# Eight gather buffers in the join of layer 0, and a wait for all gathers ahead of its arithmetic

**Trace summary.** One profiled execution on the slowest core, in us unless ns is written; L12 is line 12 of the kernel. 1 busy time (PEld: TensorE's weight loads), 2 busy tenths in 40 slices (PEclk: granted clock), 3 DMA queues, 4 the chain that ended last, 5 costly groups with the idle time before them and its releaser, 6 DMA issues. The chain is left out here.

```text
span 2968.6 us, 44710 instructions
## 1 busy us (share of the span) xinstructions
PE 2240.1 (75%) x15735; PEld 1468.9 (49%) x15735; DVE 1825.5 (61%) x3632; ACT 1168.6 (39%) x2599; POOL 995.7 (34%) x1222
## 2 busy tenths in 40 slices
PE   5488887999999999976456424659977765759990
PEld 3244443555555555544345323437866652538880
DVE  8788885766766676637333244979466668953333
ACT  3366664655655565543012132431011114633330
POOL 4512210555555555525712372000000004752330
PEclk8699998999999999985578755875576667769995
DMA  3311213724413400001145442233422102224543
GB/s 115 96 23 44 44 23 111 195 94 160 146 47 100 160 5 1 1 1 33 52 142 171 124 99 60 83 96 126 124 58 44 43 1 49 47 70 164 181 160 90
DMA packets 216752, 251.09 MB, mean 85 GB/s; under 512 B 63062, under 2 KB 197370, under 8 KB 215194
## 3 DMA queue, kind: packets, MB, share of 16 engines
q1 hardware_dynamic: 193658, 211.95, 24.8%
q0 software_dynamic: 14432, 32.17, 3.4%
q10 hardware_dynamic: 8448, 4.20, 0.6%
HBM read 193.03 MB, written 125.41 MB: 107 GB/s over the span
## 5 line engine op out<-in xcount | busy, mean ns | idle before, releaser
L1005 ACT ACTIVATE a_p<-a_s_ps,a_nmax 128x512 f32<-128x512 f32 (+3 forms) x512 | 266.8, 546 | 98.6 <-DVE a_nmax L919 98.6
L919 DVE TENSOR_REDUCE a_nmax<-a_s_ps 128x2 f32<-128x1024 f32 (+3 forms) x256 | 204.8, 821 | 138.5 <-PE a_s_ps L820 133.6
L977 POOL TENSOR_SCALAR a_p<-a_p,a_rden 128x512 f32<-128x512 f32 (+3 forms) x512 | 262.6, 531 | 14.1 <-DVE a_rden L926 14.0
L597 DVE TENSOR_REDUCE a_shift<-a_s_ps 128x2 f32<-128x1024 f32 (+3 forms) x256 | 202.1, 819 | 52.6 <-PE a_s_ps L504 50.6
L1016 ACT COPY a_e<-a_pt_ps 128x1024 f32<-128x1024 f32 (+3 forms) x256 | 174.5, 713 | 112.4 <-PE a_pt_ps L833 112.4
L833 PEld LDWEIGHTS a_pt_ps<-ident,a_p 128*128 128x128 f32 x1280 | 147.7, 141 | 126.9 <-issue 67.8
L662 ACT ACTIVATE a_e<-a_s_ps 128x1024 f32<-128x1024 f32 (+1 forms) x192 | 166.0, 884 | 108.1 <-PE a_s_ps L504 108.0
L815 PE MATMUL a_s_ps<-a_kT,a_qT 64*128 64x512 f32 (+3 forms) x1024 | 191.2, 469 | 7.0 <-ACT a_p L1005 2.4
L833 PE MATMUL a_pt_ps<-ident,a_p 128*128 128x128 f32 x1280 | 174.4, 276 | 17.3 <-ACT a_e L1016 17.3
L2850 DVE TENSOR_TENSOR f_act<-f_silu,f_gu 128x256 f32<-128x256 f32 x156 | 65.6, 421 | 167.3 <-ACT f_silu L2829 167.0
L847 PE MATMUL a_y_ps<-a_e,a_v 128*64 128x512 f32 (+3 forms) x1024 | 155.6, 447 | 9.2 <-DVE acc L938 4.7
(11 more groups left out here) (479 smaller groups left out, 5332.7 us busy)
## 6 DMA issues: line engine op xcount, KB each, us to landing
f_w<-in_wgud SPq DMA_DIRECT2D x39, 768.0 KB, 4.4
l_band<-in_fir_long SPq DMA_DIRECT2D x16, 768.0 KB
x_w<-in_w SPq DMA_DIRECT2D x78, 128.5 KB, 2.2
x_xr<-x_d SPq DMA_DIRECT2D x78, 128.0 KB, 2.2
y_d<-x_yr POOLq DMA_DIRECT2D x78, 128.0 KB, 2.3
parts_d<-p_parts SPq DMA_DIRECT2D x16, 384.0 KB, 2.5
a_qs<-parts_d SPq DMA_DIRECT2D x96, 64.0 KB
a_ks<-parts_d SPq DMA_DIRECT2D x96, 64.0 KB
```

The lines of the kernel that those rows point to most:

```text
L597: last = nc.vector.tensor_reduce(shift[n % 2][:, i, :], bank_of("q", g)[:, :, c:c + (i + 1) * P], AX.X, ALU.max, negate=True)
L919: last = nc.vector.tensor_reduce(nmax[g % 4][:, 2 * at:2 * at + 2], s_ps[g % 2][:, :, c:c + width(i)], AX.X, ALU.max, negate=True)
L977: last = nc.gpsimd.tensor_scalar(piece, piece, rden[g % 4][:, 2 * at + h:2 * at + h + 1], 1.0, ALU.mult, ALU.mult)
L1005: last = nc.scalar.activation(p[g % 4][:, h, c:c + width(i)], s_ps[g % 2][:, h, c:c + width(i)], ACT.Exp, bias=nmax[g % 4][:, col], accum_ ...
```

**Timings so far.**

- time, median of 3 runs: 2965.21 us (2964.17 to 2972.26)
- the profiled execution's own time: 2970.35 us
- its span: 2968.6 us
- mean granted TensorE clock: 0.817
- the join's first gather issued: 1688.5 us
- the join's last gather issued: 1807.7 us
- its 96 gathers on GpSimd: 940 / 944 / 1073 ns (min / median / max)
- the next stage's first load issued: 1826.60 us

**Task.**

```python
x = L0_attn_x                                  # (8, 512, 128)
xn = _layernorm(x, axis=-1)
s = _L0_attn_ref(xn, wq, wk, wv, wo)           # its last step: attn @ wo.T
g = _silu(_L0_ffn_ref(xn, ...))                # shared + routed (top 3 of 31 experts) + residuals
x = x + s * g
xn = _layernorm(x, axis=-1)                    # what layer 1 begins with
```

**Change tried.** The gather buffers become eight, one for each sequence, so that GpSimd never waits for one to come free. Ahead of the first `mixed`, VectorE waits on the semaphores of all eight buffers, each for its 12 gathers.

```diff
--- before.py
+++ after.py
@@ join0
-        Y = 4
+        Y = B
         yg = [sb(f"yg{i}", [P, NB, TOPK, P]) for i in range(Y)]
...
+            for b in range(B):
+                v.wait_ge(yg_in[b], 16 * TOPK * NB)
             mixed(0)
             for b in range(B):
                 v.wait_ge(g_ready, b + 1)
```

**Forecast.** The prediction took the gathers to set the join's pace, with seven sequences' work falling behind them after the wait: 2965.2 + 52.6 - 1 = 3016.8 us. It predicted 3017 us, range 3008 to 3023 us.

**Outcome.** New time over old: 1.0172, so slower.

| | before | after |
|---|---|---|
| time, median of 8 runs each | 2968.51 us | 3019.96 us |
| ratio, 95% interval | | 1.0172 (1.016 to 1.0184) |
| span of the profiled execution | 2968.6 us | 3019.1 us |
| first gather issued | 1688.5 us | 1687.6 us |
| last gather issued | 1807.7 us | 1806.4 us |

The kernel is 51.45 us slower by the medians. The two profiled spans differ by 50.5 us, and the table divides it: -0.9 us ahead of the join (1687.6 against 1688.5), +51.6 us in it (1877.26 - 1687.6 = 189.7 against 1826.60 - 1688.5 = 138.1), -0.2 us behind it. So the whole loss lies in the join.

The account below looks back on a forecast made before the run.

Parts of the forecast that it names:

- What bounds the join: In the join, gathers set the pace at 15.06 us a sequence, while VectorE needs only 7.6 us of it.
- The buffers: Four extra gather buffers in the join remove nothing; the last gather should land at about 1810 us again.
- The main cause: In the join, the wait puts seven sequences' work behind the last gathers; `mixed(7)` starts some 52.6 us later than 1810.17.
- The sum: In the join, about 7.1 us to the first variance plus six rounds at 7.6 us, 45.5 us: some 52.6 us.
- What might lengthen a round: In the join, ScalarE's Silu table or the normalized rows' store could add a few tenths per round, at most some 4 us.
- What might come back: TensorE's clock might be at its upper level when the next stage starts, saving up to 8 us; 1 us taken off.
- The way to another outcome: Join gathers alone run over 50 us faster, giving about 2965 us; chance within 0.3% 0.02, faster by over 0.3% 0.01.

**Why the prediction was right, and which of its terms were off.**

**What bounds the join.** The forecast was that GpSimd's gathers set the pace, 15.06 us a sequence, and that VectorE needs only half of it. That held. Without the wait the join took 138.1 us with four buffers and 138.5 us with eight.

**The buffers.** They were said to remove nothing, since a buffer always came free in time. With the eight buffers alone the kernel took 2970.53 us against 2970.01 us before (ratio 1.0004, 0.9995 to 1.0014).

**The main cause.** The wait for all gathers puts the arithmetic of seven sequences behind the last gather, where it had been hidden under the gathers. After the last gather the kernel before had one sequence left to do; the changed one has eight. The last `mixed` begins 51.94 us after the first (1809.23 to 1861.17), the join grew by 51.6 us, and the kernel by 51.45 us. The dose confirms it: with the wait cut to six of the eight sequences the kernel took 2991.08 us (21.1 more), with the wait for four 2970.39 us (no more). That isn't in proportion to the time for which VectorE is held, but follows the later of two times: gathers in at 121.7 us, or VectorE's start + 52 us. VectorE has 121.7 - 52 = about 70 us to spare at the start, and the first four sequences are in at 61.4.

**The sum.** 52.6 us were forecast for seven steps, 7.1 + 45.5. They measured 7.03 + 6 x 7.49 = 51.9. This term was some 0.7 us too large, and most of it lies in the round: it was taken up to the end of the variance (1795.11 to 1802.69, 7.58 us), while in the changed kernel the next `mixed` starts 0.09 us before the variance ends (1846.20 against 1846.12 + 0.17). The gathers were not what lengthened it. From the start of `mixed` to the start of the variance it was 7.41 us under the gathers, in the trace before, and 7.40 us in the last sequence there, behind them; and with the wait for four sequences the rounds took 7.49 us with gathers beside them. The step behind the last `mixed` was 0.3 us shorter than before (16.1 us to the next stage's first load against 16.4), as VectorE waited 1.13 us for the store of the normalized rows and not 1.48.

**What might lengthen a round.** Neither ScalarE's table of Silu nor the store of the normalized rows did: in the steady round the table was loaded 0.28 us before `mixed` ended (1849.41 against 1849.69), and VectorE had no idle time. The Trainium skill, page "ScalarE: Activation LUTs", section "What ACT_TABLE_LOAD costs", gives 1283 ns for the load and about 1380 ns of drain with every change of table. By that rule, as an estimate, the Silu would begin at 1850.79, and the round would be longer. The trace agrees with the load (1.28 us) and not with the drain: the Sqrt begins at 1847.40, 0.01 us after its load's end. The measurement decides.

**What might come back.** This step missed. 1 us was taken off because TensorE's matmuls stand closer and its clock might be up when the next stage starts. The granted clock was 0.50 through the whole join, with TensorE busy 5.88 of 10 us in one stretch, and also in the next stage from its first matmul at 1881.6 us until after 1900 us; before the change it rose at the same point of that stage, some 20 us after its first matmul, where the forecast read 16 us of it. From its first load to the end the kernel took 1141.84 us against 1142.0. Nothing came back. That the kernel grew by 51.45 us, where 52.6 - 1 = 51.6 were forecast, is in part luck: this error of 1 us and the 0.7 us of the rounds, with the 0.3 us behind them, offset each other. The predicted 3016.8 us lies 3.2 us under the measured 3019.96 because the kernel before measured 2968.51 us beside the change, against the 2965.21 us that the sum began from.

**The way to another outcome.** It was that gathers undisturbed by VectorE run over 50 us faster. The 96 gathers were issued over 118.8 us with VectorE at rest, against 119.2 us with it at work in the kernel before (0.4 us more) and 120.2 us in the one with the eight buffers alone (1.4 us more). The Trainium skill, page "SBUF — State Buffer", section "SBUF: two separate sides", says that a VectorE instruction in its two-port mode locks GpSimd out of writing the descriptors of its DMAs. No run here shows whether an instruction of this join uses that mode; the gathers took at most 1.4 us longer beside VectorE's work, and not 50.

**What to carry to other kernels.**

A pipeline whose producer is slower than its consumer gains nothing from more buffers; look whether the producer ever waits for a buffer (here it didn't, 0.3 us between any two gathers) before adding them. A wait for all of the input costs the consumer's whole work less one piece, here 52 us; a wait for a part is free as long as the consumer, started late, still catches up before the last piece lands, and the buffers hold what arrives meanwhile. That agrees with the Trainium skill, page "DMA: Bandwidth & Descriptors", section "Rules for kernel authors": issue a DMA early and wait for it late. Here a wait for four of eight sequences was free with eight buffers, and cost 4.8 us of the join with four; a wait for six cost 21 us. For five, which was not run, the same sum gives an estimate of 7 us: they are in at 76.6 us (1765.05 - 1688.5 in the trace before), against 70 to spare.

**What the runs showed of the hardware.**

- VectorE and GpSimd's gathers lengthen each other's instructions, but little. With VectorE at rest until the last gather, the normalization had at most 347 ns an instruction (median 340), and beside the gathers of the kernel before up to 493 (median 341). The slowest gather was 1021 ns against 1073, and with the eight buffers alone 1347, with the wait for four 1466. Over the stage the gathers took 0.4 us (kernel before) to 1.4 us (eight buffers alone) longer. In the kernel before the longer normalizations (1.21 us for four and not 1.11) left VectorE's round as it was, 7.41 us from the start of `mixed` to the start of the variance against 7.40.
- TensorE's granted clock was 0.50 while it was busy 8.09 us of each of three stretches of 15 us on end (1820 to 1865 us, 54%). In the next stage, with matmuls almost without a break from 1881.6 us on, it was still 0.50 up to 1900 us and 0.76 in the 2 us behind; in the kernel before it rose in the same way, 0.50 up to 1850 us with the first matmul at 1830.8 us.
